# Square roots on ScalarE in place of powers on GpSimd for the norms at both ends of a graph network, with new engine orders

### What is the reference?

```python
def layernorm(x):                       # over the 128 features, no weights
    m, v = mean(x), var(x)
    return (x - m) / sqrt(v + 1e-5)
def reference(x, adj, mask, weight, w_ih, w_hh, b_ih, b_hh, w_conv, bias):
    A = (adj != 0)                      # 256 x 256 per graph
    h = relu(layernorm(x))              # 256 nodes x 128 features per graph
    for l in range(5):                  # gated graph convolution
        m = A.T @ (h @ weight[l])
        i_r, i_z, i_n = split(m @ w_ih.T + b_ih)
        h_r, h_z, h_n = split(h @ w_hh.T + b_hh)
        r, z = sigmoid(i_r + h_r), sigmoid(i_z + h_z)
        h = (1 - z) * tanh(i_n + r * h_n) + z * h
    x = x + h * mask
    d = (adj.sum(-1) + 1e-5) ** -0.5
    h = relu(layernorm(x))
    return x + d[:, None] * (adj @ (d[:, None] * (h @ w_conv))) + bias
```

### What was edited?

Graphs 0 and 1 take their first norm from ScalarE's square root (with eps as the bias) and VectorE's reciprocal; add_eps and root1 are no longer called for them. The last graph's second norm is done in the same way, tile by tile (root_of_last, last_inverse), with ve_d_eps, the degree term times eps, made once on GpSimd. ScalarE starts with an activation of the square root where it had one of the sigmoid; the function load_sigmoid is defined and not called; load_sqrt is called after the last candidate. One of the three keep_up calls around the last flips is left out. The order lists of all four engines are rewritten; sum_adj calls, among others, stand later.

```diff
         @block.scalar
             act.wait_ge(const_done, 3)
-            nc.scalar.activation(spare_act[:], spare_act[:], ACT.Sigmoid)
+            nc.scalar.activation(spare_act[:], spare_act[:], ACT.Sqrt)
+            def root1(c):
+                act.wait_ge(norm1_by_dve[c], MOMENTS1[c])
+                nc.scalar.activation(ve1[c][:], mv1[c][:, 1, :], ACT.Sqrt, bias=eps[:, 0:1]).then_inc(root1_done[c], 1)
+            def load_sigmoid():
+                nc.scalar.activation(spare_act[:], spare_act[:], ACT.Sigmoid)
+            def load_sqrt():
+                nc.scalar.activation(spare_act[:], spare_act[:], ACT.Sqrt)
+            def root_of_last(t):
+                c = K * LAST + t
+                act.wait_ge(end_by_dve[LAST], MOMENTS_LAST[t])
+                act.wait_ge(ve_d_eps_done, 1)
+                nc.scalar.activation(root_last[:, t:t + 1], mv2[LAST][:, 1, t:t + 1], ACT.Sqrt,
+                                     bias=ve_d_eps[:, c:c + 1], scale=ve_d[:, c:c + 1]).then_inc(root_last_done[t], 1)
...
-            v_high(); first_n_hi(0); t_high(0); sum_adj(0, 0); first_n_hi(1); t_high(1); u_high(0)
-            p_high(0); norm1(2); first_n_hi(2); p_high(1); t_high(2); update_gate(0)
-            reset_gate(0); norm1(3); first_n_hi(3); update_gate(1); t_high(3); reset_gate(1)
+            root1(0); v_high(); first_n_hi(0); t_high(0); root1(1); first_n_hi(1); t_high(1)
+            p_high(0); u_high(0); norm1(2); p_high(1); first_n_hi(2); reset_gate(0)
+            update_gate(0); t_high(2); reset_gate(1); norm1(3); p_high(2); first_n_hi(3)
...
-            reset_gate(19); update_gate(19); relu_h2(0); candidate(19); copy_g(0); relu_h2(1)
-            relu_h2(2); copy_g(1); scale_y(0); copy_g(2); scale_last_h2(); scale_y(1)
+            update_gate(18); candidate(18); reset_gate(19); relu_h2(0); update_gate(19)
+            candidate(19); load_sqrt(); copy_g(0); relu_h2(1); relu_h2(2); copy_g(1)
+            root_of_last(0); root_of_last(1); copy_g(2); scale_last_h2(); scale_y(0); scale_y(1)
...
         @block.vector
+            def inverse1(c):
+                dve.wait_ge(root1_done[c], 1)
+                nc.vector.reciprocal(inv1[c][:], ve1[c][:]).then_inc(norm1_by_dve[c], 1)
+            def last_inverse(t):
+                dve.wait_ge(root_last_done[t], 1)
+                nc.vector.reciprocal(inv2d[LAST][:, t:t + 1], root_last[:, t:t + 1]).then_inc(last_inverse_done[t], 1)
...
-            stats1(0); moments1(0); add_eps(0); norm1(0); stats1(1); moments1(1); bias_rz()
-            add_eps(1); stats1(2); t_low(0); moments1(2); norm1(1); add_eps(2); negate_mean(2)
-            edges(0); first_n_lo(0); first_n_lo(1); t_low(1); edges(1); stats1(3); p_low(0)
+            stats1(0); moments1(0); inverse1(0); norm1(0); stats1(1); moments1(1); t_low(0)
+            inverse1(1); first_n_lo(0); norm1(1); edges(0); stats1(2); first_n_lo(1); moments1(2)
+            t_low(1); add_eps(2); negate_mean(2); p_low(0); edges(1); u_low(0); stats1(3)
...
         @block.tensor
-            warm_up(10); flip(0); warm_up(5); z_h(0); r_h(0); flip(1); unite(0); gather_hi(0)
-            gather_lo(0); hn(0); r_h(1); z_h(1); gather_hi(1); gather_lo(1); flip(2); z_p(0)
-            r_hi(0); r_lo(0); r_hi(1); new_p(0); z_p(1); gather_hi(2); r_lo(1); z_h(2)
-            gather_lo(2); flip(3); new_p(1); hn(1); gather_hi(3); gather_lo(3); r_h(2); unite(1)
+            warm_up(10); flip(0); warm_up(5); z_h(0); r_h(0); hn(0); flip(1); gather_hi(0)
+            gather_lo(0); unite(0); z_h(1); r_h(1); gather_hi(1); gather_lo(1); r_hi(0); r_lo(0)
+            new_p(0); z_p(0); flip(2); r_hi(1); r_lo(1); gather_hi(2); z_p(1); gather_lo(2); hn(1)
+            r_h(2); new_p(1); flip(3); z_h(2); z_p(2); gather_hi(3); gather_lo(3); r_hi(2)
...
-            r_lo(19); z_h(19); z_p(19); new_p(19); flip_end(2); keep_up(2); conv_g(0); keep_up(1)
-            flip_last(0); keep_up(1); flip_last(1); conv_y(0); conv_g(1); conv_g(2); conv_y(1)
-            conv_y(2); conv_g_last(1); conv_g_last(0); conv_y_last(1); conv_y_last(0)
+            hn(19); z_h(19); new_p(19); z_p(19); flip_end(2); conv_g(0); keep_up(2); flip_last(0)
+            keep_up(1); conv_y(0); flip_last(1); conv_g(1); conv_g(2); conv_y(1); conv_y(2)
+            conv_g_last(1); conv_g_last(0); conv_y_last(1); conv_y_last(0)
```

More of the change, by code:

```diff
@@ L75, in build @@
         minus_mean2 = per(B, "minus_mean2_", [P, K])
+        root_last, ve_d_eps = sb("root_last", [P, K]), sb("ve_d_eps", [P, B * K])
         degree, ve_d, d2 = sb("degree", [P, B * K]), sb("ve_d", [P, B * K]), sb("d2", [P, B * K])
@@ L108, in build @@
         hend_ready, g_ready, y_ready = (by_graph(n) for n in ("hend_ready", "g_ready", "y_ready"))
+        root_last_done = [sem(f"root_last_done{t}") for t in range(K)]
         last_g_ready, last_y_ready = [sem(f"last_g_ready{t}") for t in range(K)], [sem(f"last_y_ready{t}") for t in range(K)]
@@ L113, in build @@
                              "n_done", "h_hi_done", "last_g_by_act"))
+        root1_done = by_graph("root1_done")
         nhi_first, h0_by_act, h2_by_act, g_done, y_scaled = (
@@ L126, in build @@
                              "h_lo_done", "zh_done"))
+        ve_d_eps_done, h2_by_dve = sem("ve_d_eps_done"), sem("h2_by_dve")
+        last_inverse_done = [sem(f"last_inverse_done{t}") for t in range(K)]
+        last_centered = [sem(f"last_centered{t}") for t in range(K)]
         inv1_done, shift1_done, inv2d_done, shift2_done, x3_done, y_by_pool = (
@@ L131, in build @@
         BY_SCALAR = (2, 3)
+        INVERSE1 = (5, 5, None, None)
         STATS1, MOMENTS1 = ((1, 2), (1, 2), (1, 2), (1, 2)), (4, 4, 4, 4)
@@ L139, in build @@
         MOMENTS2 = (6, 6, 6, 6)
-        VE2, MINUS_MEAN2, CENTERED, H2_TILE1 = (7, 7, 7, 7), (8, 8, 8, None), 8, 9
+        VE2, MINUS_MEAN2, MOMENTS_LAST = (7, 7, 7, None), (8, 8, 8, None), (5, 6)
         LAST = B - 1
@@ L356, in conv_g_last @@
                 pe.wait_ge(h2_by_act[LAST], 1)
-                pe.wait_ge(end_by_dve[LAST], H2_TILE1)
+                pe.wait_ge(h2_by_dve, 1)
                 pe.wait_ge(g_done[1 + t], 1)
@@ L385, in _ @@
             pe.wait_ge(warm_ready, 1)
-            warm_up(10); flip(0); warm_up(5); z_h(0); r_h(0); flip(1); unite(0); gather_hi(0)
-            gather_lo(0); hn(0); r_h(1); z_h(1); gather_hi(1); gather_lo(1); flip(2); z_p(0)
-            r_hi(0); r_lo(0); r_hi(1); new_p(0); z_p(1); gather_hi(2); r_lo(1); z_h(2)
-            gather_lo(2); flip(3); new_p(1); hn(1); gather_hi(3); gather_lo(3); r_h(2); unite(1)
-            r_hi(2); r_lo(2); hn(2); z_p(2); new_p(2); r_h(3); r_hi(3); flip(4); r_lo(3); z_h(3)
@@ L391, in _ @@
[L391 to L408, removed]
@@ L409, in _ @@
-            new_p(17); z_p(17); flip_end(0); r_h(18); r_hi(18); r_lo(18); hn(18); gather_hi(19)
-            gather_lo(19); new_p(18); z_h(18); z_p(18); flip_end(1); hn(19); r_h(19); r_hi(19)
-            r_lo(19); z_h(19); z_p(19); new_p(19); flip_end(2); keep_up(2); conv_g(0); keep_up(1)
-            flip_last(0); keep_up(1); flip_last(1); conv_y(0); conv_g(1); conv_g(2); conv_y(1)
-            conv_y(2); conv_g_last(1); conv_g_last(0); conv_y_last(1); conv_y_last(0)
+            warm_up(10); flip(0); warm_up(5); z_h(0); r_h(0); hn(0); flip(1); gather_hi(0)
@@ new lines, in _ @@
+            gather_lo(0); unite(0); z_h(1); r_h(1); gather_hi(1); gather_lo(1); r_hi(0); r_lo(0)
+            new_p(0); z_p(0); flip(2); r_hi(1); r_lo(1); gather_hi(2); z_p(1); gather_lo(2); hn(1)
+            r_h(2); new_p(1); flip(3); z_h(2); z_p(2); gather_hi(3); gather_lo(3); r_hi(2)
+            unite(1); r_lo(2); z_h(3); hn(2); z_p(3); new_p(2); flip(4); r_h(3); r_hi(3); r_lo(3)
+            hn(3); gather_hi(4); flip(5); z_h(4); gather_lo(4); r_h(4); new_p(3); unite(2)
+            r_hi(4); gather_hi(5); r_lo(4); gather_lo(5); hn(4); new_p(4); z_p(4); flip(6); r_h(5)
@@ new lines, in _ @@
+            r_hi(5); r_lo(5); z_h(5); hn(5); new_p(5); flip(7); z_p(5); r_h(6); gather_hi(6)
+            gather_lo(6); gather_hi(7); flip(8); hn(6); z_h(6); r_hi(6); gather_hi(8); r_lo(6)
+            new_p(6); gather_lo(7); gather_lo(8); flip(9); z_p(6); hn(7); r_h(7); r_hi(7)
+            gather_hi(9); r_lo(7); z_h(7); unite(3); r_h(8); z_p(7); new_p(7); gather_lo(9)
+            r_hi(8); r_lo(8); hn(8); new_p(8); z_h(8); flip(10); z_p(8); r_h(9); r_hi(9)
+            gather_hi(10); hn(9); r_lo(9); flip(11); gather_lo(10); z_h(9); z_p(9); new_p(9)
@@ new lines, in _ @@
+            gather_hi(11); r_h(10); r_hi(10); z_h(10); r_lo(10); gather_lo(11); flip(12); z_p(10)
+            hn(10); r_h(11); gather_hi(12); r_hi(11); r_lo(11); new_p(10); flip(13); gather_lo(12)
+            hn(11); z_h(11); new_p(11); z_p(11); unite(4); r_h(12); gather_hi(13); r_hi(12)
+            hn(12); r_lo(12); gather_lo(13); new_p(12); z_h(12); flip(14); r_h(13); z_p(12)
+            r_hi(13); r_lo(13); hn(13); gather_hi(14); new_p(13); gather_lo(14); flip(15); r_h(14)
```

(135 more changed lines are left out.)

### What does the profiler show before the change?

The page is one execution under the profiler, slowest core; times in us unless marked ns, Lnnn a source line. Parts: engine busy times, 40 slices in busy tenths (PEclk is TensorE's granted clock), DMA queues, the critical chain, the costliest instruction groups (busy, mean ns, idle before and its releaser), DMA issues.

```text
span 80.8 us, 1910 instructions; the slowest of 8 cores (79.1 to 80.8 us)
## 1 busy us (share of the span) xinstructions
PE 75.0 (93%) x572; PEld 71.4 (88%) x572; DVE 63.8 (79%) x202; ACT 58.5 (72%) x163; POOL 43.8 (54%) x71
## 2 busy tenths in 40 slices
PE   4996499999999999999999999999999999999970
PEld 4995389999999999989999989999999999878850
DVE  0468588989688899787969788779798999998560
ACT  6150379999789898948888998898697774857910
POOL 4065403994850754703940952599663676776920
PEclk9999999999999999999999999999999999999999
DMA  1969999400000000000000000000000000000052
GB/s 20 193 149 267 312 301 331 182 9 4 0 4 0 0 0 8 4 0 0 0 0 0 8 0 0 0 0 12 0 0 0 0 0 0 0 0 8 0 182 78
DMA packets 2889, 4.19 MB, mean 52 GB/s; under 512 B 320, under 2 KB 1600, under 8 KB 2880
## 3 DMA queue, kind: packets, MB, share of 16 engines
q1 hardware_dynamic: 2736, 3.94, 16.9%
q10 hardware_dynamic: 144, 0.13, 0.5%
HBM read 3.55 MB, written 0.52 MB: 50 GB/s over the span
## 4 chain that ended last, share of the span: by engine, by line
PE 74%; DVE 9%; DMA 9%; issue 3%; SPq 3%; DVEq 0%
DMA wf<-w_first 9%; PE ps_p L244 6%; PE ps_p L254 6%; PE ps_t L227 5%; PE ps_t L208 3%; PE ps_in L288 3%; PE ps_in L283 3%; PE ps_in L284 3%; PE ps_hn L272 3%; PE ps_hn L273 3%; PE ps_hn L274 3%; PE ps_r L284 3%; PE ps_r L274 3%; PE ps_r L272 3%; PE ps_r L273 3%
## 5 line engine op out<-in xcount | busy, mean ns | idle before, releaser
L808 POOL TENSOR_TENSOR zh<-z_g,h 128x256 f32<-128x256 f32 x20 | 15.0, 749 | 13.1 <-ACT z_g L468 12.8
L801 POOL TENSOR_TENSOR h_lo<-h,h_hi 128x256 fp32r<-128x256 f32 x16 | 11.8, 739 | 9.2 <-ACT h_hi L456 9.1
L611 DVE SCALAR_TENSOR_TENSOR rhn<-ps_hn,wr,r_g 128x256 f32<-128x256 f32 x20 | 9.6, 480 | 1.8 <-ACT r_g L462 0.9
L462 ACT ACTIVATE r_g<-ps_r,b_rz 128x256 f32<-128x256 f32 x19 | 9.0, 474 | 2.2 <-PE ps_r L288 2.1
L468 ACT ACTIVATE z_g<-ps_z,b_rz 128x256 f32<-128x256 f32 x19 | 9.0, 475 | 2.0 <-PE ps_z L288 1.9
L618 DVE TENSOR_TENSOR ps_in<-ps_in,rhn 128x256 f32<-128x256 f32 x20 | 8.6, 429 | 1.2 <-PE ps_in L288 0.7
L473 ACT ACTIVATE ps_in<-ps_in,wr 128x256 f32<-128x256 f32 x20 | 8.9, 445 | 0.6 <-DVE ps_in L618 0.5
L604 DVE TENSOR_TENSOR p_lo<-ps_p,p_hi 128x256 fp32r<-128x256 f32 x20 | 8.4, 420 | 1.1 <-ACT p_hi L452 1.1
L624 DVE SCALAR_TENSOR_TENSOR ps_in<-z_g,ps_in 128x256 f32<-128x256 f32 x19 | 8.1, 425 | 1.1 <-ACT ps_in L473 0.9
L244 PE MATMUL ps_p<-edge,n_hi 128*128 128x256 f32 x40 | 8.6, 296 | 0.0
L452 ACT ACTIVATE p_hi<-ps_p 128x256 fp32r<-128x256 f32 x20 | 7.7, 386 | 1.2 <-PE ps_p L254 0.8
(11 more groups left out here) (148 smaller groups left out, 260.3 us busy)
## 6 DMA issues: line engine op xcount, KB each, us to landing
adjs<-adj SPq DMA_DIRECT2D x4, 256.0 KB, 7.1
adjts<-adj_t SPq DMA_DIRECT2D x4, 256.0 KB, 7.7
xs<-x SPq DMA_DIRECT2D x4, 128.0 KB, 4.2
out<-y SPq DMA_DIRECT2D x3, 128.0 KB, 1.7
wf<-w_first SPq DMA_DIRECT2D x1, 256.0 KB, 6.9
wm<-w_rest SPq DMA_DIRECT2D x1, 256.0 KB, 7.5
wt<-w_tail SPq DMA_DIRECT2D x1, 196.0 KB, 7.8
wr<-w_recur SPq DMA_DIRECT2D x1, 195.0 KB, 2.8
```

The lines of the kernel that those rows point to most:

```text
L462: nc.scalar.activation(r_g[graph(k)][:], r_bank[k][:, 0:N], ACT.Sigmoid, bias=b_rz[:, 0:1]).then_inc(r_done, 1)
L611: nc.vector.scalar_tensor_tensor(rhn[c][:], ps_hn[:, 0:N], b_hh[:, 2:3], r_g[c][:], ALU.add, ALU.mult).then_inc(rhn_done, 1)
L801: nc.gpsimd.tensor_tensor(h_lo[c][:], h[c][:], h_hi[c][:].bitcast(F32), ALU.subtract).then_inc(h_lo_done, 1)
L808: nc.gpsimd.tensor_tensor(zh[c][:], z_g[c][:], h[c][:], ALU.mult).then_inc(zh_done, 1)
```

### How fast was the old version?

| what | value |
|---|---|
| time, median of 3 runs | 82.64 us (82.29 to 82.92) |
| profiled execution: its own time / span of the slowest core | 82.59 us / 80.8 us |
| spans of the 8 cores | 79.1 to 80.8 us |
| busy share of the span: PE, DVE, ACT, POOL | 93%, 79%, 72%, 54% |
| granted TensorE clock, slowest core | 0.998 |
| the chain that ended last, by engine | PE 74%, DVE 9%, DMA 9% (all of it w_first), issue 3% |

### What was predicted before the run?

TensorE was taken to bound the middle, busy all 6.00 us from 14 to 20 us, so only front and tail could move the end. Terms -0.35 + 1.0 + 0.25 = +0.9 us gave 83.5 us, range 82.0 to 84.7.

### Faster or slower?

Change in run time: +1.6%.

| | before | changed |
|---|---|---|
| time, median of 4 runs each | 82.47 us (82.24 to 82.92) | 83.61 us (83.45 to 83.95) |
| ratio, 95% interval | | 1.0158 [1.0124, 1.0191] |
| spans of the 8 cores, profiled execution | 79.1 to 80.8 us | 80.6 to 81.7 us |

The forecast was 83.5 us, in a range of 82.0 to 84.7. The profiled execution of the changed kernel took 83.95 us.

A forecast was written before the change was run, and what follows sets the result against it.

The forecast's parts named there:

- The load makes TensorE wait some 1.0 us, which it never gets back: Front, first sigmoid at about 14 us: the sigmoid table's 1.28 us load falls there, saturated TensorE loses 1.0 us for good.
- graph 0's reset gate would come 0.9 us later: Front: following the new order with old durations, r_g of graph 0 comes about 0.9 us later.
- The front's new order earns 0.35 us: Front: hn(0) goes ahead of w_first and graph 0's gathers ahead of unite(0), an estimated 0.35 us gained.
- Replacing GpSimd's power in front saves nothing, as the warm-up matmuls hold TensorE until about 5.4 us anyhow: Front: removing graph 0's power on GpSimd gains nothing, since the first ten warm-up matmuls hold TensorE until about 5.4 us.
- The third load costs the tail 0.25 us: Tail: 1.28 us and a spare activation exceed ScalarE's 0.90 us idle; relu_h2(1) and convolutions behind it come about 0.25 us later.
- The way that was named as the strongest to the other side: Load slips into idle ScalarE time ahead of reset_gate(0), stall vanishes, front's gain stays: not slower, about 82.3 us.

### Why the forecast came out right, and which of its terms did not

**The main cause of the slowdown is the sigmoid table's load at about 13 us.** ScalarE began with the square root's table, nothing called for the sigmoid's until the first gate, and so 1.28 us of load fell between first_n_hi(2) and reset_gate(0), on an engine that was busy before and after it. TensorE waited: its hn(1), the hidden state's product for graph 1's candidate, overwrites a bank that is free only once the reset gate of graph 0 is done. It has no spare time later in the layers to make this good (busy 45.00 of 45.00 us from 22 to 67 us, before and after). Shown twice: moving that load into idle time at 6.6 us brought the changed kernel from a ratio of 1.0158 to 1.0018 [0.9986, 1.005] against the kernel before; and putting the same load alone into the kernel before, by one word, took it from 81.98 to 83.56 us, a ratio of 1.0193 [1.0144, 1.0242].

The forecast added up three terms to +0.9 us; the measured medians differ by 83.61 - 82.47 = 1.14 us.

- *The load makes TensorE wait some 1.0 us, which it never gets back*: right in mechanism, a little small. From unite(0), TensorE's product with the first layer's weights, to the last gate matmul, moving the load into idle time gave back 59.97 - 58.68 = 1.29 us, and putting it into the kernel before cost 60.69 - 59.51 = 1.18 us. Of the 1.29 us, 1.0 is lost at hn(1), as forecast, and 0.2 more at r_h(2), which waits for the reset gate after it. Together that is nearly the load's own 1.28 us: ScalarE, busy 5.77 of 6.00 us from 14 to 20 us in the kernel before, had little slack to absorb it. That graph 0's reset gate would come 0.9 us later was near too: it starts at 13.93 us where it started at 12.85 (medians of the cores).
- *The front's new order earns 0.35 us*: right within what one can read. With the load out of the way, the stretch behind unite(0) is 59.51 - 58.68 = 0.83 us shorter than before, as hn(0) and graph 0's gathers now stand ahead of it; but unite(0) starts 0.3 us later (9.02 us against 8.70, medians of the cores in different executions). About 0.5 us is left, to some 0.3 us: by as much unite(0) moves between executions with one and the same TensorE order (8.70, 8.76 and 9.00 us in the kernel before and its two variants).
- *Replacing GpSimd's power in front saves nothing, as the warm-up matmuls hold TensorE until about 5.4 us anyhow*: right in size, not on every core in its reason. From the moments of graph 0 to the start of its normalising the change needs 0.56 us (3.91 to 4.47, core 0) where it was 1.18 us (3.49 to 4.67, core 2), and TensorE's first flip starts at 5.48 us before and after, in the median of the cores. But in the kernel before it ranges from 5.42 to 5.79 us, and on four cores it starts 0.75 us behind the start of the normalising (4.67 and 5.42 on core 2), so there the norm, and with it the power, was what it waited for. In the changed kernel five cores start at 5.48 or 5.49 us although the norm was ready earlier, which is the warm-up, and the other three at 4.90 to 5.22.
- *The third load costs the tail 0.25 us*: wrong. From the last gate matmul to the last result it takes 9.10 us, before 9.13. The step that failed took the load's start from the old timeline, behind a candidate that started at 70.66 us; in the new order the last graph's candidate starts 0.43 us earlier (70.23) beside a last gate matmul that starts at the same time. By the order lists that has two reasons: relu_h2(0) no longer stands right ahead of the candidate, and VectorE, which now does reset_h(19) ahead of new_h(18), has the candidate's input done at 70.16 us where it was 70.52. Load and spare activation then take almost exactly the time in which ScalarE would have idled, and relu_h2(1) starts 0.08 us later (72.35 against 72.27), which TensorE doesn't feel: it loads the last gathers' weights at 76.22 us, before at 76.27.
- *Not in the forecast: the stores.* scale_y(0) now runs behind the last graph's norm, so that graph 0's store is issued beside the others, and the time from the last result to the end grew from 2.20 to 2.63 us in the median of the cores. With scale_y(0) alone moved in this way, that time was 2.39 us in the kernel before, and the kernel took 82.47 us against 81.98, a ratio of 1.0026 [0.999, 1.0062]: seen in the traces, not resolved in the times.

So the sum was near because two misses offset each other: a tail term of 0.25 us that did not exist, and a store term of about 0.4 us in the traces that was overlooked. That they nearly cancel is luck. With the terms as read, -0.5 + 1.2 + 0.0 + 0.4 = +1.1 us, of which the first and the last are read from single executions. The way that was named as the strongest to the other side, the load slipping into an idle moment, is what the changed kernel shows when its load is moved to 6.6 us: 82.05 us beside 81.98 for the kernel before, no gain where the front's 0.35 us was to stay. With scale_y(0) moved forward again as well, it took 81.60 us, a ratio of 0.9964 [0.9925, 1.0002], which still includes no difference.

What remains open is how much of the 0.5 us in front belongs to the square roots and how much to the order; neither was run alone, nor were the square roots of the last norm.

### What carries over to other kernels?

In this kernel the function that opens the program decided where the next table load fell. If the first activation loads another table than the main loop needs, ask for the main loop's table by a spare activation where ScalarE waits for data, or the load lands in front of the first real use. Price a load by the engine's slack at that place and not by its length alone: the same 1.28 us cost 1.2 to 1.3 us at 13 us, and nothing that could be measured at 6.6 us or at 70.7 us. And take the start of a moved instruction from the new order, not from where it stood in the old trace.

### What did the runs show of the hardware?

- In these traces a table load cost its own length and no more. On core 1 of the changed kernel the activation ahead of it ended at 12.74, the load ran from 12.75 to 14.03, and the sigmoid behind it started at 14.05. The Trainium skill, "ScalarE: Activation LUTs", section "What ACT_TABLE_LOAD costs", gives about 1283 ns for the load, which this trace bears out, and about 1380 ns more for a drain at every switch, which it does not: there are 0.03 us of idle time around the load here, and the measurement decides.
- The load sits right ahead of the activation that first needs the other table and has the line of that activation (L478, reset_gate), and the program's first load did not wait for what its activation waits for: it starts at 0.73 us, while the constants, for which the activation waits, are written up to about 0.9 us. The Trainium skill, the same page, section "Step-by-step: what each stage is for", says that the compiler places it right before the activation that needs it; the trace agrees.
- The square root on 128x2 elements took 0.30 us on ScalarE and the reciprocal 0.17 us on VectorE, together 0.47, where the power on GpSimd took 0.70 to 0.72 us (core 2 of the kernel before).
